# Background weight splitting under the first attention: 39 units of 1024 columns in four buffers, in place of 20 units of 2048 in two

## The diff under test

The constant `SPLITS` sets four buffers for raw columns and four for pairs, each half as wide. Every weight but `wq2` is cut into two units, which makes 39. A table `fetch` says which units are loaded in which group: two before the groups, and the other 37 spread over groups 1 to 26. The units loaded in group G are stored in group G + 2. A load waits until GpSimd has finished the unit four before it, instead of two before it.

```diff
--- before.py
+++ after.py
@@ -165,6 +165,7 @@
 EROWS = KROWS + 2
 RT = 64
 SLOTS = 4
+SPLITS = 4
 NHB = 2 * B
 
 
@@ -844,11 +845,14 @@
         masked = c.sem("masked")
     else:
         mask_set, pair_ready, prep_own = c.sem("mask_set"), c.sem("pair_ready"), c.sem("prep_own")
-        raw_in, pair_out = ([c.sem(f"{n}{p}") for p in range(2)] for n in ("raw_in", "pair_out"))
+        raw_in, pair_out = ([c.sem(f"{n}{p}") for p in range(SPLITS)] for n in ("raw_in", "pair_out"))
         buffers = Arena(spare)
-        raws = [buffers.take([P, 2048]) for _ in range(2)]
-        prepared = [buffers.take([P, 2, 2048], F16) for _ in range(2)]
-        assert len(prep) < G_ALL - 3
+        raws = [buffers.take([P, 1024]) for _ in range(SPLITS)]
+        prepared = [buffers.take([P, 2, 1024], F16) for _ in range(SPLITS)]
+        span, ahead = G_ALL - 6, 2
+        fetch = {G: range(ahead + (G - 1) * (len(prep) - ahead) // span, ahead + G * (len(prep) - ahead) // span)
+                 for G in range(1, span + 1)}
+        fetch[0] = range(ahead)
 
     def prob_of(unit):
         return prob[unit % NP_BUF // 4][:, unit % 4]
@@ -930,8 +934,8 @@
                                    pattern=[[1, P]], channel_multiplier=-1)
             steps = 0
             for i, (src, n, dst, scale, integer) in enumerate(prep):
-                raw, pair = raws[i % 2][:, 0:n], prepared[i % 2][:, :, 0:n]
-                pool.wait_ge(raw_in[i % 2], 16 * (i // 2 + 1))
+                raw, pair = raws[i % SPLITS][:, 0:n], prepared[i % SPLITS][:, :, 0:n]
+                pool.wait_ge(raw_in[i % SPLITS], 16 * (i // SPLITS + 1))
                 if integer:
                     pool.tensor_copy(raw, raw.bitcast(I32)).then_inc(prep_own, 1)
                     steps += 1
@@ -939,8 +943,8 @@
                 pool.tensor_scalar(raw, raw, scale, None, ALU.mult).then_inc(prep_own, 1)
                 steps += 1
                 pool.wait_ge(prep_own, steps)
-                if i >= 2:
-                    pool.wait_ge(pair_out[i % 2], 16 * (i // 2))
+                if i >= SPLITS:
+                    pool.wait_ge(pair_out[i % SPLITS], 16 * (i // SPLITS))
                 pool.tensor_copy(pair[:, HIGH], raw).then_inc(prep_own, 1)
                 steps += 1
                 pool.wait_ge(prep_own, steps)
@@ -959,20 +963,20 @@
 
             def raw_load(i):
                 src, n, dst, scale, integer = prep[i]
-                if i >= 2:
-                    sp.wait_ge(pair_ready, i - 1)
-                raw = raws[i % 2][:, 0:n].rearrange("p (c f) -> p c f", c=src.shape[1])
-                sp.dma_start(raw.bitcast(I32) if integer else raw, src).then_inc(raw_in[i % 2], 16)
+                if i >= SPLITS:
+                    sp.wait_ge(pair_ready, i - SPLITS + 1)
+                raw = raws[i % SPLITS][:, 0:n].rearrange("p (c f) -> p c f", c=src.shape[1])
+                sp.dma_start(raw.bitcast(I32) if integer else raw, src).then_inc(raw_in[i % SPLITS], 16)
 
             def pair_store(i):
                 src, n, dst, scale, integer = prep[i]
                 sp.wait_ge(pair_ready, i + 1)
-                sp.dma_start(dst, prepared[i % 2][:, :, 0:n]).then_inc(pair_out[i % 2], 16)
+                sp.dma_start(dst, prepared[i % SPLITS][:, :, 0:n]).then_inc(pair_out[i % SPLITS], 16)
 
             shift_rows(0)
             if not causal:
-                raw_load(0)
-                raw_load(1)
+                for i in fetch[0]:
+                    raw_load(i)
             late = [(hb, e) for hb in range(FIRST_LOADS, SLOTS) for e in range(2)]
             for G in range(G_ALL):
                 if G + 1 < G_ALL:
@@ -984,17 +988,18 @@
                         sp.wait_ge(p_ready, G * NU)
                     heads.load(sp, G // 2 + SLOTS - 1, G % 2, qk, mask)
                 if not causal:
-                    if 3 <= G < len(prep) + 3:
-                        pair_store(G - 3)
-                    if 2 <= G - 1 < len(prep):
-                        raw_load(G - 1)
+                    for i in fetch.get(G - 2, ()):
+                        pair_store(i)
+                    if G >= 1:
+                        for i in fetch.get(G, ()):
+                            raw_load(i)
                 elif 4 <= G < 12:
                     k, half, part = (G - 4) // 4, (G - 4) // 2 % 2, slice((G - 4) % 2 * 1024, (G - 4) % 2 * 1024 + 1024)
                     sp.dma_start(scr["ew_to"][:, 5, k, half, part], scr["ew"][5, k, :, half, part]
                                  ).then_inc(scr["ew_in"], 16)
             if not causal:
-                for p in range(2):
-                    sp.wait_ge(pair_out[p], 16 * ((len(prep) + 1 - p) // 2))
+                for p in range(SPLITS):
+                    sp.wait_ge(pair_out[p], 16 * ((len(prep) + SPLITS - 1 - p) // SPLITS))
 
         @block.tensor
         def _(pe):
@@ -2499,10 +2504,18 @@
         return ap.rearrange("(c p) n -> p c n", p=P)
 
     prep = []
+
+    def halves(src, dst, scale, integer):
+        src, half, cols = chunks(src), src.shape[0] // P // 2, src.shape[0] * src.shape[1] // P // 2
+        for k in range(2):
+            prep.append((src[:, k * half:(k + 1) * half], cols, dst[:, :, k * cols:(k + 1) * cols], scale, integer))
+
     for e in range(E_N):
-        prep += [(chunks(a["w1"][e]), 2048, ew[e, 0], WSCALE, False), (chunks(a["w2"][e]), 2048, ew[e, 1], WSCALE, False)]
+        halves(a["w1"][e], ew[e, 0], WSCALE, False)
+        halves(a["w2"][e], ew[e, 1], WSCALE, False)
     prep.append((chunks(a["wq2"]), DC * D, lw, 16.0, False))
-    prep += [(chunks(a[n]), DC * F2, lf[k], 2.0 ** -14, True) for k, n in enumerate(("gate", "up", "down"))]
+    for k, n in enumerate(("gate", "up", "down")):
+        halves(a[n], lf[k], 2.0 ** -14, True)
 
     def phase(tag, run, *args):
         with ExitStack() as stack:
```

## What the kernel has to compute

```python
x = x + xattn0(ctx, ctx, layernorm(x), mask)   # 16 heads of 16, softmax over 512 keys
x = x + block(layernorm(x))                    # causal attention, then top-2 of 8 experts (w1, w2)
x = x + xattn1(layernorm(x), ctx)              # one head of 256
x = x + ffn(layernorm(x))                      # int32 gate, up, down times 1/127, silu
```

## Baseline

| what | value |
|---|---|
| time, median of 3 runs | 1927.41 us (1920.27 to 1931.72) |
| profiled execution, its own time | 1929.95 us |
| span of that execution | 1928.1 us |
| TensorE busy | 1695.2 us (88%) |
| VectorE busy | 1256.8 us (65%) |
| ScalarE busy | 1077.9 us (56%) |
| GpSimd busy | 578.3 us (30%) |
| scaling of a 128 x 2048 unit on GpSimd (L939), 150 to 480 us | 16 times, mean 5363 ns |
| cast of such a unit (L944) | 16 times, mean 1889 ns |
| subtraction for such a unit (L947) | 16 times, mean 4082 ns |
| row maxima of 128 x 1024 (L1173), 150 to 480 us | 236 times, mean 1218 ns |

### Its profile

One profiled execution on the slowest core, in us unless ns is written; L12 is line 12 of the kernel. 1 busy time (PEld: TensorE's weight loads), 2 busy tenths in 40 slices (PEclk: granted clock), 3 DMA queues, 4 the chain that ended last, 5 costly groups with the idle time before them and its releaser, 6 DMA issues. The chain is left out here.

```text
span 1928.1 us, 40032 instructions
## 1 busy us (share of the span) xinstructions
PE 1695.2 (88%) x13793; PEld 1045.7 (54%) x13794; DVE 1256.8 (65%) x2258; ACT 1077.9 (56%) x2084; POOL 578.3 (30%) x487
## 2 busy tenths in 40 slices
PE   7979888999799799999774599999999659999997
PEld 4642222222376344444464488888888535555555
DVE  6769888899366577787377255555555457666763
ACT  5527788888554377777552244444444235555552
POOL 5634699850141033333257100000000233222000
PEclk9988999999999699999886799999999869999999
DMA  6742666530133122110524222222221332222000
GB/s 221 241 148 72 209 210 218 198 108 15 58 112 121 56 65 77 49 51 19 224 101 172 76 55 61 56 60 55 63 60 55 120 130 71 86 77 65 33 12 22
DMA packets 111011, 188.08 MB, mean 98 GB/s; under 512 B 17040, under 2 KB 83616, under 8 KB 107040
## 3 DMA queue, kind: packets, MB, share of 16 engines
q1 hardware_dynamic: 104160, 168.52, 27.0%
q0 software_dynamic: 6144, 16.79, 2.6%
q10 hardware_dynamic: 576, 1.05, 0.1%
HBM read 112.12 MB, written 69.74 MB: 94 GB/s over the span
## 5 line engine op out<-in xcount | busy, mean ns | idle before, releaser
L1173 DVE TENSOR_REDUCE a_nm<-a_psS 128x2 f32<-128x1024 f32 (+1 forms) x384 | 431.5, 1174 | 36.5 <-PE a_psS L1023 28.5
L1153 ACT ACTIVATE a_prob<-a_psE 128x512 f32<-128x512 f32 (+2 forms) x660 | 333.9, 563 | 89.5 <-PE a_psE L1045 89.0
L1045 PE MATMUL a_psE<-wall 50*128 50x512 f16 (+3 forms) x1024 | 278.4, 348 | 29.6 <-DMA wall<-a_nrow 17.1
L1023 PE MATMUL a_psS<-wall 49*128 49x512 f16 (+4 forms) x1024 | 277.2, 359 | 28.3 <-DVE a_nm L1173 11.7
L1760 ACT ACTIVATE rows<-ex_psH,ex_b 128x256 f32<-128x256 f32 x312 | 130.5, 469 | 216.8 <-PE ex_psH L1791 216.8
L1791 PE MATMUL ex_psH<-ex_xT,wall 128*128 128x256 f16 x1872 | 232.6, 275 | 7.0 <-issue 3.6
L1805 PE MATMUL ex_psY<-wall,ex_hl 128*128 x1872 | 229.9, 273 | 1.3 <-DVEq L1707 0.4
L1045 PEld LDWEIGHTS a_psE<-wall 50*128 50x128 f16 x1024 | 74.7, 94 | 246.2 <-ACT a_prob L1153 98.3
L2003 POOL DMA_INDIRECT la_yg<-s_ys,slots x64 | 63.9, 998 | 475.8 <-POOLq L2512 457.3
L1791 PEld LDWEIGHTS ex_psH<-ex_xT,wall 128*128 x1872 | 182.7, 98 | 34.1 <-issue 12.1
L1805 PEld LDWEIGHTS ex_psY<-wall,ex_hl 128*128 128x128 f16 x1872 | 179.1, 98 | 32.1 <-issue 10.8
(11 more groups left out here) (279 smaller groups left out, 2938.6 us busy)
## 6 DMA issues: line engine op xcount, KB each, us to landing
s_qk<-wall SPq DMA_DIRECT2D x32, 512.0 KB, 3.2
wall<-s_qk SPq DMA_DIRECT2D x128, 128.0 KB
xall<-in_w SPq DMA_DIRECT2D x16, 1024.0 KB, 11.6
s_ew<-xall SPq DMA_DIRECT2D x16, 1024.0 KB, 8.9
wall<-s_ew SPq DMA_DIRECT2D x14, 1024.0 KB, 10.1
rows<-s_xs SPq DMA_DIRECT2D x39, 256.0 KB, 2.6
s_ys<-ex_yo SPq DMA_DIRECT2D x39, 256.0 KB, 2.2
t_xin<-in_x SPq DMA_DIRECT2D x16, 512.0 KB, 4.0
```

Source lines behind the costliest of these rows:

```text
L1023: last = pe.matmul(psS[:, bank, col:col + n], Q6[s][at:at + SROWS, pr, t * P:(t + 1) * P], K6[s][at:at + SROWS, pr, 0:n], start=True, stop ...
L1045: last = pe.matmul(psE[unit % NE][:, col:col + w], K6[s][at:at + EROWS, pr, t * P:(t + 1) * P], Q6[s][at:at + EROWS, pr, S - w:S], start=T ...
L1153: act.activation(prob_of(unit)[:, 0:w], psE[unit % NE][:, 0:w], ACT.Exp, scale=ESC).then_inc(p_ready, 1)
L1173: dve.tensor_reduce(nm[G % NM_BUF][:, t, :, i], psS[:, at:at + 2, 0:n], axis=AX.X, op=ALU.max, negate=True).then_inc(s_free, 1)
```

## Timing with the edit

Change in run time: -0.36%.

The changed kernel takes 1918.22 us in the median of 20 runs (1915.37 to 1921.64), the kernel before 1925.51 us in 20 runs beside it: a ratio of 0.9964, 95% interval 0.9955 to 0.9973, or 7.3 us. The profiled execution has a span of 1919.9 us (1928.1 before).

The account below looks back on a forecast made before the run. VectorE's row maxima and TensorE bound the first attention, slowed by the weight splitting. Of at most 21 us recoverable, 15.7 us being row-shift waits, it took 16 us: 1911 us, range 1900 to 1924.

Parts of the forecast that it names:

- What bounds the phase: First attention: VectorE's row maxima and TensorE set the undisturbed pace, 1.026 us an instruction, ten to a group, 10.3 us.
- The bound of 21 us: From 200 to 380 us, 155 VectorE instructions take 159 us at the undisturbed pace, so at most 21 us return.
- The shift's queue should be empty when it is issued: Spread over 26 groups, DMA moves about 1.5 MB a group, about 7.5 us, less than a group; four buffers allow earlier loads.
- I take 16 us: Gain taken for the whole change, 16 us to 1911 us, beside 15.7 us of TensorE idle put down to the row shift.
- Attention is locked to the split's pace: First attention: one 2048-column unit takes GpSimd longer than a group, so store and load go out late and delay attention.
- Queues behind: The next group's tiny row shift queues behind a 1 MB load: issued 294.41, awaited at 301.08, after 1.59 us TensorE idle.
- The fear of slower, half-wide rows keeping the queue full: Half-wide store rows lower the DMA rate; six more groups wait 1.59 us each, about 10 us more: 1937 us; chance 0.06.

## Looking back

### Why the prediction was partly right, and wrong in its size

**The main cause.** In the first attention TensorE may start a group's shifted scores only when a tiny transfer, the row shift (twice 2 KB), has put that group's row maxima in place. The change spread the transfers of the splitting (the background work that loads later weights, splits them on GpSimd and stores the pairs) over more groups and halved the pieces, and the row shift meets fewer of them in flight: TensorE's wait for it fell from 15.7 to 8.3 us in the first attention, and the phase got 9.2 us shorter in the profiled executions (346.8 to 337.6 us between its first and last copy of rows), the whole kernel 7.3 us in the median. The rest of the loss is the same wait, in 9 groups instead of 14. With loads of 128 columns in place of 1024 and all else kept, no group waited and the kernel took 1906.16 us, 12 us less than the changed kernel (9.8 us of it within the phase, 337.6 to 327.8 us; where the rest comes from is open). With the stores moved behind the last group instead, no group waited either, and the phase was as short (327.8 us). So what the change left on the table comes from loads and stores in flight together, over 1 MB of them ahead of one row shift. How they delay it is not shown.

**What bounds the phase: right, its size in part by luck.** The forecast had VectorE and TensorE set an undisturbed group, at 10.3 us; a group without a wait lasts 10.58 us. The bound of 21 us on what could come back was good for the whole kernel: with loads of 128 columns it was 19.8 us (1925.92 us beside it to 1906.16). But the 21 us were worked out for 180 us of the phase, and at 10.58 us a group those hold 16 us of it, while the whole phase lay 18.8 us above undisturbed groups; the group taken too short made up for what lies outside the 180 us.

**"The shift's queue should be empty when it is issued": this step failed.** The forecast took the transfers of the splitting as 1.5 MB a group at 200 GB/s, 7.5 us, as the mean over 26 groups, and set that against a whole group. Both halves were wrong. Units are whole: loads go about 1, 2, 1, 2, stores two groups later meet them, and five groups had 2 MB ahead, as much as before the change; these were 0.83 to 1.60 us too long each. Evening that out so that no group had over 1.5 MB gave 1915.67 us and waits of 4.5 us. And a transfer doesn't begin with the group: stores and loads go out 4.2 us after the row shift, behind the loads of the heads; the last of them had been issued only 2.3 to 3.7 us before the rows were copied in the groups that waited, and TensorE started 9.1 to 10.4 us after that issue. Nor is the mean rate what counts: in the nine groups that waited, all 16 DMA engines together were busy for only 0.23 to 0.42 of the last 4 us but 0.6 before TensorE started. Which engines the row shift needed, and what else they had to do, stays open.

**"I take 16 us": the term that was mis-sized.** The forecast had 15.7 us of waits for the row shift and said that some would remain, but took nothing off for it; 8.3 us remained, and the kernel gained 7.3 us, 0.36%, where a gain of over 0.5% had been given a chance of 0.70. It also booked the gain as the worth of spreading. Spreading alone, 20 whole units over 26 groups, took 1927.36 us, no gain: 8 groups instead of 14 waited, each about 2.2 us too long instead of 1.3. Halving alone, two halves in each of 19 groups, took 1935.01 us, 9 us more than the kernel before. Only both together make a burst smaller in most groups.

**"Attention is locked to the split's pace": half right.** In the kernel before, store and load did go out late, as the forecast said, because SyncE waited for GpSimd:

```profile
284.52 4.08 POOL L947 TENSOR_TENSOR xall<-xall 128x2048 f16<-128x2048 f32 x1
...
288.62 0.36 SPq L970 DMA_DIRECT2D s_ew<-xall  x1
289.03 0.43 SPq L965 DMA_DIRECT2D xall<-in_w  x1
```

The subtraction ends at 288.60 us and the store is issued at 288.62, 1.4 us after SyncE had issued the last of the heads' loads. But what TensorE waited for was the row shift, which was issued on time, 0.6 us after its copy began. GpSimd's pace by itself can hold attention too: with two halves a group and loads of 128 columns the row shift came out over 4 us late, because SyncE stood in a wait for GpSimd, and the kernel took 1923.20 us. How much of the loss before the change is transfers and how much GpSimd's pace, which sets when they go out, was not separated; relieving GpSimd alone, by spreading whole units, gained nothing.

**"Queues behind": not shown as a matter of queue order.** The forecast had the row shift stand behind a 1 MB load in SyncE's queue. Issued from ScalarE, on a queue of its own, it was still awaited 6.6 to 7.4 us after its copy had begun in the seven groups that waited (5.9 to 7.1 us on SyncE's queue), and the kernel took 1952.83 us, since ScalarE's issuing stretched nearly every group to about 11.5 us. But in the first of the seven the last load had gone out 7 us earlier, DMA moved only 50 GB/s, and it still took 6.0 us from issue to TensorE's start, so this run alone does not settle it. On SyncE's own queue, with two halves a group and little to load, a row shift issued 2.1 us after a store of 0.5 MB (300.05 and 302.18 us) released TensorE at 304.61, 4.6 us after that store's issue, while such stores took 7.3 us to land in the median. So it does not seem to wait until all ahead of it has landed. What holds is that it comes late when over 1 MB of loads and stores has gone out ahead of it. Whether the order within a queue, a few engines with more to do, or the memory does it stays open.

**The fear of slower, half-wide rows keeping the queue full** has some truth: two halves a group were 9 us slower than the kernel before with the same bytes. How much of that is row width and how much four issues in place of two was not separated. By an estimate from the windows of 200 to 380 us, GB/s divided by the DMA share, a full share moved 315 to 323 GB/s there and 323 to 338 GB/s in the kernel before, so the width costs a few per cent of the rate at most.

### What to carry to other kernels

When bulk transfers share the DMA engines with a tiny transfer on the critical path, cost the largest burst that goes out ahead of the tiny one, not the mean of bytes over time: write out per step what is issued, of which kind, and how long before the tiny transfer. Spreading and cutting smaller helped only together here, and only where the burst itself shrank: a group with 1 MB ahead cost nothing, one with 1.5 MB up to 1.6 us, most of it where two loads and one store made them up, and one with 2 MB 0.8 to 1.6 us in the changed kernel. A low DMA share in the windows just before the wait ends says that the rate of all engines is not the limit, and that the next question is which engines are. Waits for a background engine belong behind the issue of the urgent transfer with slack to spare, since a slow drift (1.5 us a group here) shows only after some groups.

### What the runs showed of the hardware that was not expected

A wait can cost more than its length. In the run that spread 20 whole units over 26 groups the profile shows this start after a long idle time, and these windows, one around it and one right behind it:

```profile
410.95 0.60 PE L1049 MATMUL a_psE<-wall 50*128 50x512 f16 x1 [2.48 <-DMA wall<-a_nrow]
```

```profile
380.00:440.00 60.00, 56.47 (x383) 15.91 (x383) 52.07 (x54) 49.14 (x100) 33.46 (x12) 0.94 0.40 131
411.00:416.00 5.00, 5.00 (x22) 0.88 (x22) 3.04 (x3) 3.44 (x8) 4.97 (x1) 0.50 0.12 46
```

After 2.48 us of idle TensorE the matmul took 0.60 us (0.39 us is usual), the granted clock was 0.50 from 411 to 416 us, the lower of its two levels (1.2 GHz in place of 2.4), with 1.00 before the wait and again from 418 us on, and the group came out 4.5 us too long. With loads of 128 columns, and no waits, the clock was 1.00 in the four stretches from 200 to 440 us.

Half a unit is a little over half the work on GpSimd: scaling, casting and subtracting 128 x 1024 took 2.77, 1.04 and 2.13 us, twice 5.94 us for a whole unit, where the whole took 5.36, 1.89 and 4.08 us, 11.33 us together.

A tiny transfer on a queue of its own gained nothing that shows. Issued from ScalarE just behind a store and a load of 0.5 MB from SyncE, it took 6.8 us from issue to the start it released, and 6.0 us in the first group, where DMA moved only 50 GB/s. On SyncE's queue, behind one store of 0.5 MB and small loads, the same transfer took 2.4 to 3.0 us in the groups that waited for it.

A load can be far from landed while the DMA engines are nearly idle. In the same run GpSimd waited until 153.20 us for a load of 0.5 MB issued at 138.51, and from 142 to 152 us the DMA share was 0.13, by an estimate two of 16 engines.
